# GNN on one core: right projections stored by a node's rank among those with edges, and a weighted scatter in sets of four tiles

### What is the reference?

```python
h = jnp.maximum(_layernorm(x), 0.0)
x = x + segment_sum(edge_weight[:, None] * h[dst], src, N)         # weighted scatter
h = jnp.maximum(_layernorm(x), 0.0)
def gatv2_conv(x, src, dst, Wl, Wr, att, bias, heads, ch, concat): # src, dst with a self loop per node
    xl = (x @ Wl).reshape(n, heads, ch)
    xr = (x @ Wr).reshape(n, heads, ch)
    g = xl[src] + xr[dst]
    e = jnp.einsum('ehc,hc->eh', leaky_relu(g, 0.2), att)
    alpha = softmax of e over the edges of each dst
    out = segment_sum(alpha[:, :, None] * xl[src], dst, n)
    return (concatenated or averaged over heads) + bias
h = relu(gatv2_conv(h, ..., 4 heads x 128))
x = x + gatv2_conv(h, ..., 1 head x 256)
```

### What does the change do?

The weighted scatter takes four tiles at a time (98 sets; ten products a set in place of three a pair, four gathers and four additions in a row) and keeps four sets in flight in place of six pairs; the zero fill goes. A node's right row now goes to a table row by its rank among nodes with edges, and nodes without edges are stored too, from the table's end downwards. A tile needs a run of 128 rows of that table from the rank of its first node, whose number SP reads from SBUF into a register; so each tile has its own load, and `spread_last` goes.

```diff
+M = 4
...
-def weighted_scatter(nc, k, x, x1, firsts_d, lasts_d, lastv, xe):
...
+def weighted_scatter(nc, k, x, x1, firsts_d, lasts_d, lastv, rowv, pads):
...
+    T, U = k["t"], 4
+    assert T % M == 0
+    SETS = T // M
+    at_block = [P * i * (i + 1) // 2 for i in range(M + 1)]
...
-            for n in range(PAIRS):
-                sp.wait_ge(s["sums_ready"], n + 1)
-                sp.dma_start(xe[n * 2 * P:(n + 1) * 2 * P, :].rearrange("(p j) w -> p j w", j=2),
-                             zeros[:].unsqueeze(1).to_broadcast([P, 2, xe.shape[1]])).then_inc(cleared, 16)
...
+            for table in pads:
+                sp.dma_start(table, zeros[:, 0:table.shape[1]]).then_inc(cleared, 16)
+            for q, (values, idx) in enumerate(((lastv, k["lastidx"]), (rowv, k["rowidx"]))):
+                sp.wait_ge(s["place_t_ready"], q + 1)
+                for c, (first, width) in enumerate(CH):
...
+            sp.wait_ge(at_first_in, 16 * NC)
+            for c in range(NC):
+                n = min(P, T - c * P)
+                sp.dma_start(k["begin"][0:1, c * P:c * P + n], at_first[0:n, c:c + 1]).then_inc(begin_in, 16)
...
-                nc.tensor.matmul(a[:, 0:D], one[c][:], h[:, 0, :], start=True, stop=False)
-                nc.tensor.matmul(a[:, 0:D], two[c][:, 0:P], h[:, 1, :], start=False, stop=True)
-                nc.tensor.matmul(a[:, D:2 * D], two[c][:, P:2 * P], h[:, 1, :], start=True,
-                                 stop=True).then_inc(s["acc_ready"], 1)
+                for j in range(M):
+                    for i in range(j, M):
+                        ins = nc.tensor.matmul(a[:, j * D:(j + 1) * D],
+                                               same[c][:, at_block[i] + j * P:at_block[i] + (j + 1) * P],
+                                               h[:, i, :], start=(i == j), stop=(i == M - 1))
+                ins.then_inc(s["acc_ready"], 1)
...
-            pipeline(pe, PAIRS, U, [(1, row_of), (7, total), (3, histogram)])
+            pipeline(pe, SETS, U, [(1, row_of), (5, total), (3, histogram)])
...
-                nc.vector.tensor_scalar(one[c][:], r[:, 0:P], src(0), w(0), ALU.is_equal, ALU.mult)
-                nc.vector.tensor_scalar(two[c][:], r[:, 0:2 * P], src(1), w(1), ALU.is_equal, ALU.mult)
-                nc.vector.scalar_tensor_tensor(out=met[c][:, 0:P], in0=r[:, 0:P], scalar=src(0),
-                                               in1=k["before"][:, P:2 * P], op0=ALU.is_equal, op1=ALU.mult,
-                                               accum_out=before[c][:, 0:1])
-                nc.vector.scalar_tensor_tensor(out=met[c][:, P:3 * P], in0=r[:, 0:2 * P], scalar=src(1),
-                                               in1=k["before"][:], op0=ALU.is_equal, op1=ALU.mult,
-                                               accum_out=before[c][:, 1:2]).then_inc(s["same_ready"], 1)
+                wait_count(dve, s["same_ready"], t.n - 1)
+                for i in range(M):
+                    ins = nc.vector.tensor_scalar(same[c][:, at_block[i]:at_block[i + 1]], r[:, 0:(i + 1) * P], src(i),
+                                                  w(i), ALU.is_equal, ALU.mult)
+                for i in range(M):
+                    ins = nc.vector.scalar_tensor_tensor(out=met[c % 2][:, at_block[i]:at_block[i + 1]],
+                                                         in0=r[:, 0:(i + 1) * P], scalar=src(i),
+                                                         in1=k["before"][:, (M - 1 - i) * P:], op0=ALU.is_equal,
+                                                         op1=ALU.mult, accum_out=before[c][:, i:i + 1])
+                ins.then_inc(s["same_ready"], 1)
                 nc.vector.tensor_tensor(way[c][:], k["dump"][:], cols[c][:, :, 0],
...
-            pipeline(dve, PAIRS, U, [(4, moments), (0, stage), (3, offset), (2, match), (2, hot), (4, index),
-                                     (5, inverse), (3, statistics), (5, shift)])
-            dve.wait_ge(s["counted"], PAIRS)
+            pipeline(dve, SETS, U, [(4, inverse), (0, stage), (3, offset), (4, shift), (2, match), (3, index), (2, hot),
...
+            nc.vector.tensor_scalar(empty[:], counts[:], 0.0, float(SKIP), ALU.is_equal, ALU.mult)
+            nc.vector.scalar_tensor_tensor(out=gap[:], in0=counts[:], scalar=0.0, in1=k["after"][:, 0:NH],
+                                           op0=ALU.is_equal, op1=ALU.mult).then_inc(s["empty_ready"], 1)
...
+            nc.vector.tensor_tensor(placed[1][:], bank[1][:, 0:NH], gap[:], ALU.add).then_inc(s["placed_ready"], 1)
...
                 pool.wait_ge(s["gidx_ready"], t.n + 1)
                 wait_count(pool, s["normed"], t.n - U + 1)
                 settle(pool, k["passed"]["pool"])
-                for i in range(2):
+                for i in range(M):
...
-                wait_count(pool, added, 32 * t.n)
+                wait_count(pool, added, 16 * M * t.n)
                 settle(pool, k["passed"]["pool"])
-                for i in range(2):
+                for i in range(M):
                     pool.indirect_dma_start(x1, bass.IndirectOffsetOnAxis(sidx[t.slot][:, i:i + 1], 0),
-                                            sums[t.slot][:, i, :], None, bounds_check=k["n"] + 2 * P - 1,
+                                            sums[t.slot][:, i, :], None, bounds_check=k["n"] + M * P - 1,
                                             compute_op=ALU.add).then_inc(added, 16)
-            pipeline(pool, PAIRS, U, [(9, scatter), (1, gather)])
-            pool.wait_ge(lastv_out, 16 * NC)
...
+            pipeline(pool, SETS, U, [(6, scatter), (1, gather)])
+            pool.wait_ge(values_out[1], 16 * NC)
             for c in range(NC):
-                pool.indirect_dma_start(k["lastpos"][:, c:c + 1], None, lastv.rearrange("(v o) -> v o", o=1),
-                                        bass.IndirectOffsetOnAxis(k["last_dst_i"][:, c:c + 1], 0),
-                                        bounds_check=lastv.shape[0] - 1).then_inc(lastpos_in, 16)
...
-        nc.gpsimd.tensor_copy(at[S.q][:, 0:w], k["lastidx"][:, bass.ds(S.start, w)]).then_inc(s[at_ready], 1)
+        nc.gpsimd.tensor_copy(at[S.q][:, 0:w], k["rowidx"][:, bass.ds(S.start, w)]).then_inc(s[at_ready], 1)
...
-def spread_last(nc, k, name, xe):
-    T, W = k["t"], xe.shape[1]
-    with ExitStack() as ctx:
-        ph = Phase(nc, ctx, name)
-        row = ph.sb("row", [P, NC, W])
-        row_in, stored = ph.sem("row_in"), ph.sem("stored")
-        block = ctx.enter_context(nc.Block())
-        @block.gpsimd
-        def _(pool):
-            for c in range(NC):
-                pool.indirect_dma_start(row[:, c, :], None, xe,
-                                        bass.IndirectOffsetOnAxis(k["lastpos"][:, c:c + 1], 0),
-                                        bounds_check=T * P - 1).then_inc(row_in, 16)
-        @block.sync
-        def _(sp):
-            sp.wait_ge(row_in, 16 * NC)
-            tiles = xe[0:T * P, :].rearrange("(t p) w -> t p w", p=P)
-            for c in range(NC):
-                n = min(P, T - c * P)
-                sp.dma_start(tiles[c * P:c * P + n, P - 1, :], row[0:n, c, :]).then_inc(stored, 16)
-            sp.wait_ge(stored, 16 * NC)
...
-                sp.dma_start(xe_rows[c % 3][:].rearrange("p j b w -> p j (b w)"),
-                             xe[bass.ds(t.n * P, 4 * P), :].rearrange("(j p) w -> p j w", p=P)
-                             ).then_inc(xe_in[c % 3], 16)
+                for j in range(4):
+                    first = sp.value_load(k["begin"][0:1, bass.ds(t.n + j, 1)], min_val=0, max_val=k["n"])
+                    sp.dma_start(xe_rows[c % 3][:, j].rearrange("p b w -> p (b w)"),
+                                 xe[bass.ds(first, P), :]).then_inc(xe_in[c % 3], 16)
...
-                                        rk[r][:, S.j, 1:2], None, ALU.is_equal).then_inc(s["pick_ready"], 1)
+                                        k["place"][:, 0:1], None, ALU.is_equal).then_inc(s["pick_ready"], 1)
...
-                    pe.wait_ge(xe_in[c % 3], 16 * (4 * t.u + c // 3 + 1))
+                    pe.wait_ge(xe_in[c % 3], 64 * (4 * t.u + c // 3 + 1))
...
-    xe = dram("xe", (2 * T * P, F2 + 2))
-    xe1, xe2 = xe.rearrange("(r i) w -> r (i w)", i=2), xe[0:T * P, :]
+    xr1, xr2 = dram("xr1", (N + P, F1 + H)), dram("xr2", (N + P, F2 + 2))
...
-            weighted_scatter(nc, k, x, x1, firsts_d, lasts_d, lastv, xe1)
-        node_projections(nc, k, x1, W1l, W1r, xl1, xe1)
-        spread_last(nc, k, "spread1", xe1)
-        edge_softmax(nc, k, "ed1", xl1, xe1, oute1, flags_d, ranks_d, k["a1"], H)
+            weighted_scatter(nc, k, x, x1, firsts_d, lasts_d, lastv, rowv,
+                             (xr1[N:N + P, :], xr2[N:N + P, :]))
+        node_projections(nc, k, x1, W1l, W1r, xl1, xr1)
+        edge_softmax(nc, k, "ed1", xl1, xr1, oute1, flags_d, ranks_d, k["a1"], H)
         join_tiles(nc, k, "join1", oute1, H)
```

(98 more changed lines are left out.)

129 lines of the change are left out of this document (65 added, 64 removed).

### What does the profiler show before the change?

How to read it: one execution, slowest core, us unless ns; L and a number is a source line. 1 busy time by engine, 2 the same in 40 slices (tenths; PEclk the granted TensorE clock), 3 DMA queues, 4 the chain that set the end, 5 groups by cost and what they waited for, 6 DMA issues and landing times. The chain is left out here.

```text
span 6990.1 us, 125627 instructions
## 1 busy us (share of the span) xinstructions
PE 4706.7 (67%) x25196; PEld 3804.7 (54%) x25196; DVE 5234.4 (75%) x21641; ACT 3909.2 (56%) x10518; POOL 3925.4 (56%) x3950
## 2 busy tenths in 40 slices
PE   1244444444699999996888877999999977774000
PEld 0133333333599999993444437888888875442000
DVE  3255555555577777788999978999999988886666
ACT  0122222222477767776998987888888864443333
POOL 1366666666333333334444427777777767665776
PEclk8566566666799999998999998999999999997555
DMA  6766666666555444448999966544444439997998
GB/s 214 195 132 133 134 134 131 132 134 131 143 169 173 157 155 148 152 151 292 335 343 334 343 248 203 178 163 164 156 147 153 143 120 270 280 273 237 329 314 279
DMA packets 724985, 1402.23 MB, mean 201 GB/s; under 512 B 96134, under 2 KB 309108, under 8 KB 724568
## 3 DMA queue, kind: packets, MB, share of 16 engines
q1 hardware_dynamic: 483720, 903.12, 38.9%
q0 software_dynamic: 227168, 433.28, 24.2%
q10 hardware_dynamic: 13744, 62.56, 2.5%
HBM read 863.27 MB, written 727.67 MB: 228 GB/s over the span
## 5 line engine op out<-in xcount | busy, mean ns | idle before, releaser
L1349 POOL DMA_INDIRECT ed_gl<-xl,ed_idx x784 | 826.6, 1054 | 696.2 <-ACT ed_v L1376 447.4
L1956 PE MATMUL np_op<-np_w_part,np_hTa 128*128 128x258 f32 x6256 | 1042.4, 289 | 110.4 <-DVE np_lr L1860 106.9
L1526 PE MATMUL ed_spread<-ed_xe,ed_pick 128*128 128x258 f32 x2352 | 742.0, 426 | 347.9 <-DVE ed_pick L1405 306.2
L1956 PEld LDWEIGHTS np_op<-np_w_part,np_hTa 128*128 128x128 f32 x6256 | 859.3, 190 | 171.4 <-issue 164.6
L713 ACT ACTIVATE l_hd<-l_xd,l_nm,l_rs 128x256 f32<-128x256 f32 x392 | 213.7, 592 | 1315.5 <-DVE l_nm L858 1315.5
L920 POOL DMA_INDIRECT x<-l_sums,l_sidx x392 | 626.1, 1597 | 536.3 <-DMA x<-l_sums,l_sidx 324.2
L983 POOL DMA_INDIRECT xe<-np_lr,np_at x391 | 422.2, 1080 | 898.1 <-ACT np_lr L1172 868.1
L1211 PE MATMUL np_lp<-np_w_part,np_hTa 128*128 128x344 f32 x3128 | 800.1, 339 | 66.1 <-DVE np_g L1113 66.1
L1526 PEld LDWEIGHTS ed_spread<-ed_xe,ed_pick 128*128 128x128 f32 x2352 | 403.2, 197 | 759.4 <-DVE ed_pick L1405 572.9
L732 PE MATMUL l_row<-kept_ident,l_cols 128*128 128x128 f32 x392 | 127.7, 429 | 926.6 <-DVE l_met L814 911.0
L1841 DVE SCALAR_TENSOR_TENSOR np_mix<-np_l,np_fac,np_mix 128x128 f32<-128x128 f32 x1564 | 739.1, 531 | 1.4 <-ACT np_mix L1891 1.4
(11 more groups left out here) (275 smaller groups left out, 13939.5 us busy)
## 6 DMA issues: line engine op xcount, KB each, us to landing
oute<-ed_out SPq DMA_DIRECT2D x49, 2080.0 KB
xe<-l_zeros SPq DMA_DIRECT2D x196, 516.0 KB
ed_xe<-xe SPq DMA_DIRECT2D x98, 1032.0 KB
xl<-np_lr SPq DMA_DIRECT2D x65, 1548.0 KB
np_l<-xl SPq DMA_DIRECT2D x65, 1536.0 KB
ed_xe<-xe SPq DMA_DIRECT2D x98, 516.0 KB
oute<-ed_out SPq DMA_DIRECT2D x49, 1032.0 KB
xl<-np_lr SPq DMA_DIRECT2D x65, 774.0 KB
```

The source lines that it names most:

```text
L1349: pool.indirect_dma_start(gl[t.slot % U][:].rearrange("p b w -> p (b w)"), None, xl, bass.IndirectOffsetOnAxis(idx[S.q][:, S.j:S.j + 1], 0 ...
L1526: ins = nc.tensor.matmul(spread[t.slot % 2][:, b, 0:WB], pick[t.slot % 3][:], xe_rows[c % 3][:, t.slot % 4, b, :], start=True, stop=True)
L1956: ins = nc.tensor.matmul(op[q][:, i, 0:G + 2], h[:, c * P:(c + 1) * P], w_parts[part][:, c, i, :], start=(n == 0), stop=(n == 3 * KC - 1))
```

### What were the times without the change?

| what | value |
|---|---|
| median of 3 runs | 6966.31 us (6965.62 to 6970.07) |
| profiled execution | 6991.81 us, span 6990.1 us |
| busy share PE, DVE, ACT, POOL | 67%, 75%, 56%, 56% |
| weighted scatter, first to last addition issued | 249.8 to 1797.4 us; granted clock 0.62, DMA share 0.63 in 300 to 1800 us |
| in it, zero fill of `xe` | 196 DMAs of 516.0 KB |
| in it, one pair on PE / ACT | products: 3 pieces that start 0.85 us apart; normalise 1.09 us, drain 0.56 us |
| first projections, 1860 to 3150 us | PE busy 0.94, DMA share 0.49 |
| edge softmax 1, 3200 to 4080 us | DMA share 0.95, 337 GB/s, DVE busy 831.9 us of 880 |
| second projections, 4100 to 5700 us | PE busy 0.89, DVE busy 0.94, DMA share 0.48 |
| edge softmax 2, 5750 to 6300 us | DMA share 0.93, 273 GB/s, DVE busy 490.6 us of 550 |

### Faster or slower?

Run time went down by 4.6%.

The kernel after takes 6643.88 us (median of 4 runs, 6643.57 to 6645.84) against 6968.02 us (4 runs, 6965.62 to 6970.07): a ratio of 0.9536, 95% interval 0.9519 to 0.9552, or 324 us less. The forecast was 6715 us, that is 251 us less, in a range of 6630 to 6800. The profiled execution took 6643.57 us (span 6641.9) against 6991.81 (span 6990.1), so the two traces differ by 348 us.

A forecast was written before the change was run, and what follows sets the result against it. It took POOL's issue to bound the weighted scatter, PE and DVE the projections, DMA and DVE the edge softmaxes. Savings of 239 + 47 - 15 - 20 = 251 us gave 6715 us, range 6630 to 6800.

The forecast's parts named there:

- The step on the scatter: Weighted scatter: four gathers cover the wait for additions; a set takes 13.3 us against 15.74 for two pairs, saving 239 us.
- the allowance for other engines: Weighted scatter: a set was taken at 13.3 us, where POOL issues for about 13.1 us.
- The ring of products, drain and normalise: Weighted scatter: work sharing two buffers comes close to POOL's time, at 11.8 us a set by the table.
- The zero fill ran beside this and only frees DMA: Weighted scatter: dropping the zero fill only frees DMA; no saving was counted for it.
- The projections were held to be unchanged: Projections: bound by PE and DVE with DMA half idle; extra writes for nodes without edges should fit; no term in the sum.
- Removing spread_last: Before the next stage's first load: each spread_last costs about 24 us with its barrier; both gone save 47 us.
- SP's new work: Edge softmaxes: six more issues and eight register reads per eight tiles just fit if a read is within half a microsecond; 20 us cost.
- a scatter's tail: End of the weighted scatter: a second set of positions and the first rows lengthen it, costing some 15 us.

### Why the forecast had the direction right and was 71 us too high

**Main cause.** The largest part of the 324 us is the weighted scatter: from first to last addition 1547.6 us before and 1255.8 us after, 292 us less. GpSimd issues every gather and addition there, and before it stood still for 1.62 us of each 7.87 us, until a pair's additions had landed. Next come the first projections, 115 us less, by the place of VectorE's code, as told below. With the two causes tried apart, pairs without the zero fill took 1303.7 us, sets of four with the fill 1256.6 us, sets without it 1255.8 us. The two parts of the change overlap: either alone removes the wait. Taking the fill away makes the additions land 3.8 us after the last issue begins in place of 5.1 us, and two gathers then cover them; taking sets of four puts four gathers (5.4 us) over them, and then even 5.1 us is covered. Going to sets brings a further 48 us over pairs without the fill: GpSimd's idle time ahead of the additions falls from 296.9 to 260.1 us in all, the additions themselves take 617.9 us in place of 625.3, and the gathers 414.2 in place of 417.8, as the first instruction of each run is a little longer than the last (1.62 and 1.10 us against 1.55 and 1.01 us).

**The step on the scatter** said that a set would take 13.3 us against 15.74 for two pairs, so 239 us. The mechanism (issue-bound, with the wait covered by the gathers) was right. The term was too small: a set took 1255.8 / 98 = 12.8 us, because GpSimd's issue time is the whole of it and nothing of the allowance for other engines was used. The ring of products, drain and normalise, estimated at 11.8 us, stayed under it: GpSimd waited 19.0 us for its sums in the whole stage.

**"The zero fill ran beside this and only frees DMA"** was wrong for the kernel it was said of. In pairs the fill cost 1547.6 - 1303.7 = 244 us, by delaying the additions that GpSimd waits for, at a DMA share of only 0.63. It made no difference to the sum only because the sets cover the same wait. A right sum came out of a step that did not hold.

**The projections were held to be unchanged, and gave the largest surprise:** 1310.2 us before, 1194.7 us after, 115 us less. Neither the table nor the missing fill did it. With the table by rank and no fill, but the scatter in pairs, they took 1310.0 us; with the old table and the fill, and nothing but 64 one-element memsets added ahead on VectorE, they took 1198.0 us. What differs is where VectorE's code lies. In the slow kernels VectorE stops for about 4.7 us at each of the 18 jumps back of its loop (85.4 us in all in the kernel before), and PE waits 18 times (66 us in all). PE's products then run at the lower clock for some microseconds: over the stage the granted clock is 0.95 against 1.00, and a PE instruction takes 0.159 us in the mean (1213.91 us for 7620) against 0.153 us (1140.00 us for 7461), which makes some 51 us for the stage's 7820 and accounts for the other 49. The instruction queue fetches 104 packets of 8 KB during the stage in the slow kernel and 14 in the moved one; the 90 more are five for each jump back. The Trainium skill, "Runtime: NRT & Kernel Launch", section "Instruction fetch mechanics", says that a taken branch whose target is not in the current window of two pages forces a fetch before execution can go on; the stops once a turn and the fetches that come with them agree, but no run here shows the pages themselves.

**Removing spread_last** was priced at 24 us each, 47 in all. It gave 8 us each up to the first product (35.5 to 27.5 and 26.5 to 18.7 us). The forecast began its count at the wait of 11.3 us ahead of the first gather, most of which is the barrier between stages that stays, and left out that the next stage now begins with four register reads: its first load starts 13.3 us after the last row scatter in place of 25.2, but with the reads the four loads take 3.7 us.

**SP's new work** was priced at 20 us, on the condition that a register read takes half a microsecond: with six more issues of 0.4 us and eight reads, 6.4 us of new work in eight tiles against 7.2 us free, which just fits. A read takes 0.63 us and a load 0.54 us with what stands between two of them, 8.3 us by the same count, and that does not fit. SP's wait for output in the second softmax fell from 312.9 us to 6.7 us: SP sets that stage now. With the row numbers computed and not read, the second softmax took 615.7 us in place of 660.8, so the reads cost 45 us, and the four loads by themselves nothing (617.9 us before). Not all of the 45 us is the reads' own time. With them SP also stands still for 4.2 to 5.0 us behind each of the five jumps back of its loop, without them for 0.2 to 0.3 us; that is up to about 20 us, and the forecast had no such term. Whether the loop's length or its place brings these stops was not tried. The Trainium skill, "DMA: Bandwidth & Descriptors", section "Latency and other measured facts", gives a floor of about 600 ns for a `tensor_load`. In this trace the load instruction itself takes 0.27 us (median of 349), less than that floor; it is the whole read, with the register arithmetic behind it, that comes to 0.63 us.

**The first softmax** became slower by 32 us (990.2 to 1022.0 us), which the forecast did not have. Register reads are not the cause: with the row numbers computed it took 1023.8 us, and with the reads, but the scatter in pairs, 987.1 us. That last kernel has the very softmax of the kernel after, so the cause is something that the form of the scatter shifts. What differs is the length of VectorE's stops at the loop's five jumps back, where it waits for nothing the profile shows: 45.1 us in the kernel after against 18.7 us, which is 26 of the 35 us between these two; where the other 9 us lie is not shown. The place of VectorE's code is the likeliest cause of the longer stops, as in the projections, though for this loop no run moved the code of the kernel after alone. With only VectorE's code moved, the kernel before took 1010.4 us there in place of 990.2, and its "issue" stops in this softmax grew from 27.2 to 47.7 us.

So the forecast of 251 us less was the sum of a term too small by 53 us, a missing 115 us, one too large by 31 us, a scatter's tail that cost 1 us and not 15 (34.5 to 35.2 us from the last addition to the first product), and softmaxes that cost 75 us and not 20; the 24 us between the traces' 348 and the medians' 324 are the profiled execution of before, which ran longer than its timed ones. That the time fell into the range is in part luck. The place of the code, which the forecast did not treat, gave 115 us in the projections and is the likeliest cause of the 32 us lost in the first softmax. Without both, an estimate from the stages' times is 6644 + 115 - 32 = 6727 us, 12 us above the forecast; that closeness would be luck too, as what the scatter and its tail gave beyond the forecast (53 and 14 us) is then offset by too much credit for `spread_last` (31 us) and too little cost for SP's work (23 us).

### What carries over to other kernels?

Where an issuing engine waits for its own DMAs to land, count what it has to issue meanwhile and compare it with the landing time under the traffic that runs beside it: traffic that looks harmless, here at a DMA share of 0.63, can be the wait, and either less traffic or a longer batch removes it, so the gains of the two don't add. When a stage of a rolled loop becomes faster or slower with its code unchanged, look for an "issue" stop once a turn and for instruction fetches before looking for a cause in the data. Before a per-tile register read goes to the queue engine, multiply it out against that engine's free time in its fastest stage, not its slowest, and look at what the engine loses at its loop's jumps back.

### What did the runs show of the hardware?

- 64 added instructions on VectorE made a kernel 88 us faster (6994.06 to 6906.02 us), by moving a loop's code: stops of about 4.7 us at each of 18 jumps back went away, and with them 90 of 104 instruction fetches.
- VectorE's stops at a jump back were of different lengths in kernels whose loop has the same code: 9.0 us against 3.7 us in the first softmax (45.1 against 18.7 us for five).
- SP stood still for 4.2 to 5.0 us behind each jump back of a loop of 449 instructions a turn, and for 0.2 to 0.3 us with the register reads taken out (257 instructions), both in the second softmax; in the first it stood still for 6.0 to 6.4 us without the reads as well (293 instructions).
- A row addition by indirect DMA landed 3.8 us after its issue began without the zero fill, and 5.0 to 5.1 us with the fill beside it, in pairs and in sets alike.
- A register read from SBUF took SP 0.63 us, nearly twice the issue of the load that it serves (0.33 us); the load instruction in it took 0.27 us.
- In the first softmax four loads of 258 KB with four reads in place of one load of 1032 KB cost nothing (987.1 us in one kernel against 990.2 us).
